# Slot attention and a mixture of experts on one core: routing weights through device memory, the fourth batch's slots placed later

## What was changed

Expert stage: from the second chunk on, the routing weights are turned as 24 rows instead of 16 (the third set of eight is the unsplit weight). ScalarE copies them out, SyncE stores the eight unsplit rows to device memory and loads seven of them back (experts 1 to 7), each spread to 128 partitions, 256 KB each, into space that the raw expert weights held. Expert 0 keeps its matmul. `up` gets five PSUM banks, and Gelu writes back into its bank for most tiles. In `up(c, 0)` and every `down`, the two matmuls that need only the high part are put ahead of the wait for the low part.

Attention: the fourth batch's normalisation moves behind the second `weights` on VectorE, its turned copy into step 1 on ScalarE, its second turning into step 1 on TensorE. The third batch's normalisation goes from GpSimd to VectorE. The first RMS arguments and the gate biases go from VectorE to GpSimd.

```diff
+        cw_all = w_ffn[:, 0:E * S].rearrange("p (e s) -> p e s", s=S)
-        FIRST = [bank[7], bank[5], bank[3], bank[7]]
+        FIRST = [bank[7], bank[5], bank[3], bank[0]]
+        UP5 = [bank[0], bank[3], bank[4], bank[5], bank[6]]
+        up_bank = lambda c, f: UP[f % UPR] if c == 0 else UP5[(NF * (c - 1) + f) % len(UP5)]
 # SyncE
+            sp.wait_ge(w_lo_ready, LAST + 1)
             for c in range(B - 1):
+                sp.wait_ge(cw_copied, c + 1)
+                sp.dma_start(cw_dram[c + 1], cw_rows[2 * E:3 * E, :]).then_inc(cw_stored, 16)
+                sp.wait_ge(cw_stored, 16 * (c + 1))
+                for e in range(1, E):
+                    if c:
+                        sp.wait_ge(scaled, NX * c + FH * (e + 1))
+                    sp.dma_start(cw_all[:, e, :], cw_dram[c + 1, e:e + 1, :].broadcast_to([P, S])).then_inc(cw_loaded[e], 16)
                 sp.wait_ge(y_added, c + 1)
 # GpSimd
             def first_factors(s):
+                pool.wait_ge(ln_rstd, s + 1)
+                nc.gpsimd.tensor_tensor(first_sum[:], mv[:, s, :, 1], ln_r[:, s, :], ALU.mult).then_inc(first_ready, 1)
+                pool.wait_ge(first_ready, 3 * s + 1)
+                nc.gpsimd.tensor_tensor(first_inv[:], first_sum[:], ln_r[:, s, :], ALU.mult).then_inc(first_ready, 1)
+                pool.wait_ge(first_ready, 3 * s + 2)
+                nc.gpsimd.tensor_tensor(first_arg[:, s, :], first_inv[:], rms_eps[:], ALU.add).then_inc(first_ready, 1)
...
             variance_to_rstd(1, 1)
             first_factors(1)
+            pool.wait_ge(cols_copied, 1)
+            nc.gpsimd.tensor_tensor(bias_pair[:, 0:2], cols[:, 0:2], cols[:, 3:5], ALU.add).then_inc(bias_sum, 1)
+            pool.wait_ge(bias_sum, 1)
+            nc.gpsimd.tensor_tensor(half_b[:, 0:2], bias_pair[:, 0:2], halves[:, 0:2], ALU.mult).then_inc(bias_ready, 1)
+            nc.gpsimd.tensor_tensor(half_b[:, 2:3], cols[:, 5:6], halves[:, 2:3], ALU.mult).then_inc(bias_ready, 1)
...
             variance_to_rstd(2, 2)
-            normalise(2, 0)
+            first_factors(2)
             variance_to_rstd(3, 3)
-            first_factors(2)
 # ScalarE
-            act.wait_ge(ln_copied, B)
-            for k in range(1, LAST + 1):
+            def fourth_slots():
+                first_slots(3)
+                act.wait_ge(ln_copied, B)
+            body(1, 1, None, slots=fourth_slots)     # behind attn_high
+            for k in range(2, LAST + 1):
...
             def weight_rows(b):
+                if b:
+                    if b > 1:
+                        act.wait_ge(cw_stored, 16 * (b - 1))
+                    nc.scalar.activation(cw_rows[:], MID[0:3 * E, :], ACT.Copy).then_inc(cw_copied, 1)
...
+                    held = c > 0 and not FH <= f < 2 * FH
+                    nc.scalar.activation(up_bank(c, f)[:] if held else g[:, f % GR, :], up_bank(c, f)[:],
+                                         ACT.Gelu).then_inc(gelu_done, 1)
 # VectorE
             variance_plus_eps(3, 3)
+            normalise(2, 2, 2, 1, 0)
             negate_maximum(0, 0)
...
-            first_argument(2)
...
-            normalise(3, 3, 3, 2, 1)
             invert_sums(0)
-            dve.wait_ge(ln_turned, 4)
-            nc.vector.tensor_copy(h_t[:, 3, :], FIRST[3][:]).then_inc(ln_copied, 1)
+            body(1, 1, None, behind_weights=lambda: normalise(3, 3, 3, 2, 1))
...
                         if f % FH == 0:
-                            dve.wait_ge(cw_spread, E * c + e + 1)
+                            if c == 0:
+                                dve.wait_ge(cw_spread, e + 1)
+                            elif e == 0:
+                                dve.wait_ge(cw_spread, E + c)
+                            else:
+                                dve.wait_ge(cw_loaded[e], 16 * c)
...
+                        else:
+                            nc.vector.tensor_tensor(gc[:, f % GR, :], up_bank(c, f)[:], cw_all[:, e, :],
+                                                    ALU.mult).then_inc(scaled, 1)
 # TensorE
+            def high_first(dst, w_h, w_l, a_h, start=True):
+                nc.tensor.matmul(dst, w_l, a_h, start=start, stop=False)
+                nc.tensor.matmul(dst, w_h, a_h, start=False, stop=False)
...
-            turn_norm(3, 1, FIRST[3])
-            spread_sums(0)
...
-            context(ZB, 1, 0, False).then_inc(z_done, 1)
             context(RB, 0, 0, False).then_inc(r_done, 1)
+            context(ZB, 1, 0, False).then_inc(z_done, 1)
             scores(2, 2)
-            pe.wait_ge(ln_copied, B)
-            turn_slots(3)
+            turn_norm(3, 1, FIRST[3])
             context(XNB, 2, 0, True).then_inc(xn_done, 1)
+            def fourth_slots():
+                pe.wait_ge(ln_copied, B)
+                turn_slots(3)
+            body(1, 1, None, (fourth_slots,))
...
-                if f > FH and f % FH == 0 and not (first and f <= 2 * FH):
+                if first and f > 2 * FH and f % FH == 0:
...
             def down(c, f, static):
+                pe.wait_ge(g_hi_ready, NF * c + f + 1)
+                high_first(Y[:], w_hi[:, n], w_lo[:, n], g_hi[:, f % HLR, :], start=f == 0)
                 # then the wait for the low part (v_lo_ready or g_lo_ready), and:
+                nc.tensor.matmul(Y[:], w_hi[:, n], g_lo[:, f % HLR, :], start=False, stop=f == NF - 1).then_inc(down_done, 1)
...
                     if f == 5 and ahead_too:
+                        if c:
+                            pe.wait_ge(scaled, NX * c + FH)
                         turn_norm(B + c + 1, 0, MID)
```

More of the change, by code:

```diff
@@ L104, in slot_attention_moe_kernel @@
         half_b = sb("half_b", [P, 3])
+        halves = sb("halves", [P, 3])
+        bias_pair = sb("bias_pair", [P, 2])
         key_w = sb("key_w", [P, D])
@@ L172, in slot_attention_moe_kernel @@
         tgap = sb("tgap", [P, NT, E])
-        cw = sb("cw", [P, NT, E])
-        cw_hl = sb("cw_hl", [P, NT, 2, E], f32r)
+        cw3 = sb("cw3", [P, NT, 3, E])
+        cw = cw3[:, :, 2, :]
+        cw_rows = sb("cw_rows", [3 * E, S])
+        cw_dram = nc.dram_tensor("cw_dram", [B, E, S], fp32)
+        cw_all = w_ffn[:, 0:E * S].rearrange("p (e s) -> p e s", s=S)
         cw_row = sb("cw_row", [P, B * S], f32r)
@@ L236, in slot_attention_moe_kernel @@
         y_copied, y_turned, y_added = sems("y_copied y_turned y_added")
+        cw_copied, cw_stored = sems("cw_copied cw_stored")
+        cw_loaded = [sem(f"cw_loaded{e}") for e in range(E)]
         tail_copied, tail_turned, tail_added = sems("tail_copied tail_turned tail_added")
@@ L325, in _ @@
             nc.gpsimd.memset(cw_row[:].bitcast(fp32), 0.0).then_inc(cwrow_zeroed, 1)
-            pool.wait_ge(powers_ready, 2)
+            pool.wait_ge(powers_ready, 3)
             def variance_to_rstd(n, slot):
@@ L345, in body @@
                     pool.wait_ge(sum_spread, k + 1)
+                    if k == 1:
+                        pool.wait_ge(ln_scaled, B)
                     part = bass.ds((k - 1) * WPART, WPART)
@@ L501, in copy_rms, with body @@
                 nc.scalar.activation(rms_b[:, k % 2, :], RMSB[:], ACT.Copy).then_inc(rms_copied, 1)
-            def body(k, b, lo, fill=lambda: None):
+            def body(k, b, lo, fill=lambda: None, slots=lambda: None):
                 on = lambda first, last: lo is None or first <= lo <= last
                 attn_high(k, b)
+                slots()
                 if on(1, STEPS - 3):
@@ L563, in _ @@
             copy_rms(0)
-            act.wait_ge(bias_ready, 1)
+            act.wait_ge(bias_ready, 2)
             gate_hidden(0)
@@ L569, in _ @@
             vals_top(2)
+            gate_reset(0)
             gate_update(0, 0)
-            gate_reset(0)
-            act.wait_ge(ln_copied, B)
-            for k in range(1, LAST + 1):
+            def fourth_slots():
[3 more added lines that the diff above has]
+            for k in range(2, LAST + 1):
                 body(k, k % B, None)
@@ L606, in hidden_high @@
                     act.wait_ge(xn_done, STEPS)
-                src = gc if f >= FH else g
-                nc.scalar.activation(g_hi[:, f % HLR, :], src[:, f % GR, :], ACT.Copy).then_inc(g_hi_ready, 1)
+                src = gc[:, f % GR, :] if f >= FH else g[:, f % GR, :] if c == 0 else up_bank(c, f)[:]
+                nc.scalar.activation(g_hi[:, f % HLR, :], src, ACT.Copy).then_inc(g_hi_ready, 1)
             def copy_y(c):
@@ L628, in chunk @@
                         gap(c + 1)
-                    if GR <= f < GR + FH:
+                    if GR <= f < GR + FH and c == 0:
                         act.wait_ge(v_lo_ready, len(VLOW) * c + f - GR + 1)
                     act.wait_ge(up_done, NF * c + f + 1)
-                    nc.scalar.activation(g[:, f % GR, :], UP[f % UPR][:], ACT.Gelu).then_inc(gelu_done, 1)
+                    held = c > 0 and not FH <= f < 2 * FH
```

(92 more changed lines are left out.)

7 lines of the change are left out of this document (removed).

## The computation

```python
# x: (4, 512, 128); ctx: (4, 77, 128); E = 8 experts, F = 256, TOP_K = 2
def xattn(slots, P):                      # slots = layernorm(x): the "first slots"
    k_proj, v_proj = rmsnorm(P) @ Wk.T, rmsnorm(P) @ Wv.T
    for _ in range(3):
        q = rmsnorm(slots) @ Wq.T
        attn = softmax(q @ k_proj.T * SCALE, axis=-2)
        attn = attn / (attn.sum(-1, keepdims=True) + EPS)
        slots = gru_cell(attn @ v_proj, slots)
    return slots
def ffn(xt):
    probs = softmax(xt @ Wg); topv, topi = top_k(probs, 2); topv /= topv.sum(-1)
    cw = zeros(T, E).at[rows, topi].set(topv)          # the routing weights
    moe = sum_e cw[:, e] * (gelu(xt @ Wu[e]) @ Wd[e])
    return gelu(xt @ W1) @ W2 + moe
x = x + xattn(layernorm(x), ctx)
x = x + ffn(layernorm(x))
```

## Baseline

| what | value |
|---|---|
| time, median of 3 (lowest, highest) | 229.39 us (229.06, 231.41) |
| the profiled execution's own time, and its span | 231.53 us, 229.8 us |
| granted TensorE clock, mean | 0.993 |
| busy over the span: TensorE, VectorE, ScalarE, GpSimd | 94%, 83%, 75%, 49% |
| TensorE busy from 140 to 170 us (expert stage) | 29.68 of 30 us |
| VectorE busy from 140 to 170 us | 26.72 of 30 us |
| VectorE's waits from 140 to 200 us (about two chunks) | 4.0 us for g_hi, 3.1 us for the Gelu, 0.7 and 0.5 us for TensorE |
| TensorE busy, and its granted clock, from 20 to 33 us (start of attention) | 10.58 of 13 us, 0.87 |

### Its profile

One profiled execution on the slowest core, in us unless ns is written; L12 is line 12 of the kernel. 1 busy time (PEld: TensorE's weight loads), 2 busy tenths in 40 slices (PEclk: granted clock), 3 DMA queues, 4 the chain that ended last, 5 costly groups with the idle time before them and its releaser, 6 DMA issues.

```text
span 229.8 us, 3400 instructions
## 1 busy us (share of the span) xinstructions
PE 215.6 (94%) x1053; PEld 167.9 (73%) x1053; DVE 189.9 (83%) x444; ACT 172.6 (75%) x383; POOL 111.9 (49%) x104
## 2 busy tenths in 40 slices
PE   6798889999999999999899899999999999999994
PEld 4455768888888877766567677878868888778872
DVE  4799679999899999998999969989879689575562
ACT  2686788999999997868478649587497775777761
POOL 6629544566566563200456422856517374055640
PEclk9999799999999999999999999999999999999999
DMA  6702220122220000000000000100000000010001
GB/s 169 206 1 74 63 61 15 42 60 57 57 60 16 11 11 3 11 11 0 1 3 0 0 0 1 48 0 0 1 0 24 24 0 0 0 35 15 0 0 46
DMA packets 10577, 6.50 MB, mean 28 GB/s; under 512 B 848, under 2 KB 10176, under 8 KB 10560
## 3 DMA queue, kind: packets, MB, share of 16 engines
q1 hardware_dynamic: 9856, 5.96, 9.5%
q10 hardware_dynamic: 704, 0.33, 0.6%
HBM read 4.26 MB, written 1.05 MB: 23 GB/s over the span
## 4 chain that ended last, share of the span: by engine, by line
PE 69%; DVE 7%; ACT 7%; POOL 7%; issue 7%; DMA 1%; DVEq 0%; ACTq 0%; POOLq 0%
PE bank L1074 16%; PE bank L1075 15%; PE bank L1076 15%; PE bank L1130 4%; PE bank L1106 4%; PE bank L1123 4%; PE bank L1124 3%; ACT g_hi L608 3%; PE bank L1290 2%; POOL ln_r L331 2%; ACT work L632 2%; PE bank L1262 1%; DMA x_tok<-in_x_dram 1%; POOL xn_tok L368 1%; PE bank L1144 1%
## 5 line engine op out<-in xcount | busy, mean ns | idle before, releaser
L404 POOL TENSOR_TENSOR g_lo<-work,g_hi 128x512 fp32r<-128x512 f32 x40 | 52.3, 1311 | 69.1 <-ACT g_hi L608 68.8
L608 ACT ACTIVATE g_hi<-work 128x512 fp32r<-128x512 f32 x72 | 45.2, 628 | 14.2 <-DVE work L1052 13.7
L1052 DVE TENSOR_TENSOR work<-work,bank 128x512 f32<-128x512 f32 x64 | 43.4, 681 | 12.0 <-ACT work L632 11.7
L632 ACT ACTIVATE work<-bank 128x512 f32<-128x512 f32 x72 | 42.3, 592 | 12.7 <-PE bank L1076 12.2
L1074 PE MATMUL bank<-g_lo,w_hi 128*128 128x512 f32 x72 | 29.3, 407 | 1.8 <-ACT work L612 0.8
L1074 PE MATMUL bank<-in_lo,w_hi 128*128 128x512 f32 x72 | 30.0, 417 | 0.1
L1075 PE MATMUL bank<-g_hi,w_lo 128*128 128x512 f32 x72 | 28.5, 395 | 0.0
L1075 PE MATMUL bank<-in_hi,w_lo 128*128 128x512 f32 x72 | 28.4, 394 | 0.0
L1076 PE MATMUL bank<-in_hi,w_hi 128*128 128x512 f32 x72 | 28.4, 394 | 0.0
L1076 PE MATMUL bank<-g_hi,w_hi 128*128 128x512 f32 x72 | 28.4, 394 | 0.0
L975 DVE TENSOR_TENSOR g_lo<-work,g_hi 128x512 fp32r<-128x512 f32 x32 | 22.0, 687 | 7.0 <-ACT g_hi L608 6.6
(11 more groups left out here) (160 smaller groups left out, 507.6 us busy)
## 6 DMA issues: line engine op xcount, KB each, us to landing
x_tok<-in_x_dram SPq DMA_DIRECT2D x4, 256.0 KB, 3.3
w_ffn<-in_L_ffn_Wd_dram SPq DMA_DIRECT2D x4, 256.0 KB, 3.0
w_ffn<-in_L_ffn_Wu_dram SPq DMA_DIRECT2D x3, 256.0 KB, 2.8
g_lo<-g_hi SPq DMA_DIRECT2D x12, 64.0 KB, 2.0
out_dram<-h_t SPq DMA_DIRECT2D x3, 256.0 KB, 2.3
w_ffn<-in_L_ffn_W_dram SPq DMA_DIRECT2D x2, 128.0 KB, 2.7
w_ffn<-in_L_ffn_Wu_dram SPq DMA_DIRECT2D x2, 128.0 KB, 2.8
out_dram<-h_t SPq DMA_DIRECT2D x2, 128.0 KB, 1.9
```

Source lines behind the costliest of these rows:

```text
L404: nc.gpsimd.tensor_tensor(g_lo[:, f % HLR, :], gc[:, f % GR, :], g_hi[:, f % HLR, :].bitcast(fp32), ALU.subtract).then_inc(g_lo_ready, 1)
L608: nc.scalar.activation(g_hi[:, f % HLR, :], src[:, f % GR, :], ACT.Copy).then_inc(g_hi_ready, 1)
L632: nc.scalar.activation(g[:, f % GR, :], UP[f % UPR][:], ACT.Gelu).then_inc(gelu_done, 1)
L1052: nc.vector.tensor_tensor(gc[:, f % GR, :], g[:, f % GR, :], CB[e % 2][:], ALU.mult).then_inc(scaled, 1)
```

## A guess before measuring

TensorE, busy 29.68 of 30 us, was taken to bound the expert stage. The sum was 229.4 - 4.9 - 0.5 + 0.5 - 1.5 = 223.0 us, with 223.3 us likeliest and a range of 221.0 to 226.8 us.

## Measured

Run time went down by 1.0%.

The changed kernel took 227.66 us (median of 8 executions, 226.16 to 228.43), beside 229.88 us for the kernel before (8 executions, 228.85 to 232.8). The ratio is 0.9899 with a 95% interval of 0.9863 to 0.9935: 1.0% faster, about 2.3 us. The forecast was 223.3 us with a range of 221.0 to 226.8 us, so the time lies above the range and the gain is 0.4 of what was forecast.

A forecast was written before the change was run, and what follows sets the result against it.

The forecast's parts named there:

- 4.9 us for the removed matmuls: Expert stage: seven spreading matmuls dropped in each of three chunks, 21 times 0.235 us, take 4.9 us off TensorE's path.
- 1.5 us at the start of attention: Third batch's normalisation leaves GpSimd, fourth batch's 2.3 us move later; less added GpSimd operations and fuller step 1, 1.5 us net.
- 0.5 us for the new banks and order: Expert stage: five banks and matmuls ahead of the wait cut perhaps 0.5 us of TensorE's about 2.5 us of waits.
- 0.5 us for VectorE: Expert stage: VectorE's work stays while a chunk gets 1.6 us shorter, so it nears bounding; 0.5 us taken back.
- a margin of 0.3 us: Whole kernel: the terms sum to 223.0 us, but 223.3 us was given as the likeliest case.
- one matmul, one pitch: Expert stage: TensorE runs in order, so one matmul moves the next one's start by 0.23 us; 21 give 4.9 us.
- Banks, order and loads: Expert stage: banks and order gain 0.5 us, VectorE takes 0.5 us back; loads of about 3.3 us lie mostly beside the path.
- waits for the Gelu: Expert stage: TensorE's few waits for low halves, Gelu and factors, about 2.5 us, would lose perhaps 0.5 us.
- where TensorE is nearly full: Attention step 1: the fourth batch's work comes back there, counted against the gain within 1.5 us net.

## Looking back

### Why the prediction missed

The forecast was a gain of 6.1 us (229.4 to 223.3 us): 4.9 us for the removed matmuls, 1.5 us at the start of attention, 0.5 us for the new banks and order, less 0.5 us for VectorE and a margin of 0.3 us. The measured gain is 2.3 us (ratio 0.9899, interval 0.9863 to 0.9935), and 2.5 us at full clock (229.01 to 226.47 us).

**The main cause of the gain** is the 21 matmuls taken off TensorE's list, which spread the routing weights of an expert over 128 partitions. With these alone left out, and nothing put in their place, the expert stage is 2.95 us shorter and the time at full clock 2.9 us.

**The step that failed first: one matmul, one pitch.** The forecast took 21 times 0.235 us, because TensorE was busy 29.68 of 30 us. The distance between starts is right, but a busy share of 99% does not say that TensorE never waited: in this profile a 512-column matmul is 0.39 us long and the next starts after 0.23 us, so up to 0.16 us of waiting between two of them counts as busy. TensorE was held at a few places by other engines, and there a shorter list only waits longer: pair by pair, the starts show some 1.9 us of such longer waits, 0.7 us of them at the hand-over between chunks. The second chunk, freed of seven matmuls (1.6 us), became 0.5 us shorter, the third 1.05 us, the fourth 1.4 us. The Trainium skill, "Perfetto Trace Analysis", section "Identifying the Most-Contended Engine", says that the busy share of matmuls is a poor measure of how near the limit they run, since they are pipelined. The trace agrees that the share misleads: where 99% busy promised 4.9 us, 2.95 us came.

**The place that took most back** is the hand-over between chunks, where the first `down` product waits until ScalarE has copied the finished output bank. TensorE's recorded wait there was 0.28 us in the kernel before, 0.5 us with the matmuls left out, and 0.78 us in the changed kernel, whose ScalarE also copies 24 routing rows some 4 us ahead of it: 2.3 us over three hand-overs, 0.8 us before. With the output's copy one tile earlier in ScalarE's list, and nothing else different from the changed kernel, that wait left the list and the expert stage became 0.78 us shorter; the rest of what was freed came back as the wait for VectorE's normalised rows (2.2 us, 0.8 us before). The time at full clock went from 226.47 to 224.96 us, and the 0.7 us of it that the stage does not have stays unexplained. The forecast had the hand-over's waits before it, took them for waits for the Gelu, and booked them as something the change would lessen.

**Banks, order and loads: net zero, as forecast.** With the expert part of the change alone the stage is as long as with the matmuls merely left out (117.47 and 117.51 us). Seven loads issued one behind the other took 5.0 us each in the median (3.3 us was assumed), and VectorE was never seen waiting for one: the first of the second chunk landed 4.7 us after the rows were copied out. Not forecast: the kernels with the loads show 0.25 us more outside the span.

**The second step that failed: 1.5 us at the start of attention.** With the attention part of the change alone the kernel took 228.30 us at full clock, and the kernel before with merely two unused tensors declared took 228.15 us: the part is worth nothing. The waits for GpSimd (0.9 and 1.1 us) did go, and shorter ones for the row sums, the attention weights and the copied values (0.3, 0.5 and 0.7 us) came. Of two profiled executions at full clock, the one with the new attention reaches the sums of its first step's attention weights 1.45 us sooner, counted from the sums before them, so that size was right. But the next two steps are 0.93 and 0.47 us longer than with the old attention (0.23 us of it shows with the expert part alone, too). The forecast knew that the fourth batch's work comes back there, "where TensorE is nearly full", and gave it no price of its own; it cost nearly the whole gain.

The profile before was also of an execution of 231.5 us where the median was 229.4 us: its TensorE was at the 1.2 GHz level, a granted clock of 0.50, from 26 to 29 us, after a stretch with 3.0 of 5 us busy. An execution with the same attention instructions stayed at full clock behind the same 3.0 of 5 us. The changed kernel's profile has such a slow stretch too, at 10 to 13 us. The Trainium skill, "TensorE: Matmul & The Clock Gate", section "What's actually happening", calls the number of slow matmuls variable from run to run; the executions agree: those of the kernel before had mean clocks from 0.981 to 1.0 and took 228.8 to 232.9 us.

**What nobody reckoned with** is worth 0.96 us: the two small tensors that the attention part of the change declares move the SBUF addresses of everything behind them, and the matmuls of the expert stage then start a median 229 ns apart instead of 233 ns. The kernel before with only these two declared shows it: its expert stage is 119.50 us long instead of 120.46 us.

**The sum at full clock**: 4.26 us off the expert stage (2.99 for the expert part, 0.96 for the addresses, 0.3 for the two together), 0.25 us given back outside the span, which leaves about 1.5 us given back ahead of the stage to reach the 2.5 us measured. That last term is the remainder. The one profile at full clock with the changed kernel's attention, of the kernel that copies the output sooner, shows 0.65 us of it beside the kernel with two unused tensors, with an input that landed 0.6 us later; the rest is in no trace, and why the input is late was not settled. Nor was it settled whether the change alters how often the clock falls: 5 of 8 executions after, 28 of 50 before, 3 of 12 with the attention part alone.

### What to carry to other kernels

Before pricing an instruction taken off a nearly full engine, list the places where that engine waits for another, even for 0.3 us: each of them can take back what was freed ahead of it. Here 21 matmuls were worth 60% of the distance between their starts, and putting one copy on another engine one place earlier gave 0.8 us more. Price what is moved behind a freed stretch like what is taken out of it: here 1.45 us won went again as 1.40 us lost in the two steps behind. Compare the profiled execution's own time with the median before reading a gain out of it, and compare a change that declares tensors with a kernel that only declares them.

### What the runs showed of the hardware

Two unused tensors of 20 bytes a partition, declared ahead of the matmuls' moving operands, took the median distance between starts of 128x512 fp32r matmuls from 233 to 229 ns in the expert stage, at the same full clock: 0.96 us of 120 us. Which operand's address matters was not tried.

The same instructions, from 25 to 30 us, ran at a granted clock of 0.50 in one execution and 1.00 in another; both had TensorE busy for 3.00 of the 5 us ahead of it (at 0.86 and 1.00), and the next stage began 3.4 us apart.

Seven 256 KB loads that each repeat one 2 KB row over 128 partitions, issued one behind the other within 3.2 to 3.6 us, landed after 3.1 to 5.7 us each (median 5.0 us). VectorE's multiplications of 128x512 took 681 ns each before and 685 ns in the changed kernel.
